# Expert weights loaded and split beside the end of a state-space scan, and that end written out in a new order

## The chip, the cores and the metric

The kernel runs on one core of a Trainium2 chip. The metric is the device time of one execution in microseconds (us); lower is better.

## The reference

The kernel computes one layer over 4 sequences of 1024 tokens with 256 features: a selective state-space scan, then a mixture of 16 experts with 4 picked for each token, each followed by a layer norm. Cut to what matters:

```python
zxbcdt = jnp.einsum('bld,ed->ble', u, W_in)
...
_, ys = lax.scan(step, state0, xs)                 # the scan, 8 heads of 64, 128 states
...
x = _layernorm(x + attn)                           # x1 below
...
shared = _silu_and_mul(x @ shared_gate_up_w.T) @ shared_down_w.T
shared = shared * jax.nn.sigmoid(x @ sgate_w.T)
routing_weights = jax.nn.softmax(x @ gate_w.T, axis=-1)
topk_w, topk_ids = jax.lax.top_k(routing_weights, 4)
def body(acc, ew):
    w13_e, w2_e, e = ew
    coef = jnp.sum(jnp.where(topk_ids == e, topk_w, 0.0), axis=-1)
    return acc + (_silu_and_mul(x @ w13_e.T) @ w2_e.T) * coef[:, None], None
...
x = _layernorm(x + shared + sparse_out)
```

## The kernel before, in words

There are three programs for each engine, one behind the other: `mamba`, `experts` and `combine`. All arithmetic is float32; where it goes through TensorE's faster form (`F32R`), an operand is split in a rounded part (hi, a copy by ScalarE) and the rest (lo, whole minus hi, by VectorE), and a product is three products.

**The scan (`mamba`).** A loop of `STEPS` = 36 steps. Steps 0 to 31 work on one chunk of 128 tokens each; `fills_of` puts other work into them: projections of the next block, and the shared expert for chunks some steps back (`slice_up`: six slices for a pair of chunks; `go_down`: one for a chunk; `add_shared` on VectorE adds it up and SyncE stores the sum). Steps 32 to 35 have no chunk: they only finish the shared expert and the routing of the last block. A block is four chunks. Its routing is `choose` (top 4, and a mask), `weigh`, `rank` (two matmuls over the mask), `add_ranks` and `give_slots`, which gives each token a row in each of its four experts' regions of `x_rows`, a table in DRAM. GpSimd then writes chunk m there with four indirect DMAs (`scatter`, L562), in step m + 7; the last seven chunks come after its loop. `wait_bank` holds a PSUM bank back from one fill until the fill two places before it in `order` has been read.

**Between.** `kept.place` is copied after the last `add_shared` (L1221), and every engine of `experts` starts behind it. SyncE has loaded the weights of 3 experts (`first_loads`, step 28) into a ring of 3 stages, `raw_e`; each further load waits for the split of the expert three before it. Behind the load of expert 3 SyncE writes 16 pad blocks into `x_rows` (L1339). ScalarE splits off hi for all 16 experts (L1471), VectorE lo (L1495, L1499), GpSimd the second lo of experts 11 to 15 (L1365). VectorE also lays out a table of 143 tiles (L1502 to L1522): the expert and the first row of each. It needs two constants from GpSimd (L1357, L1359) and one matmul pair (L1382). TensorE waits for all 16 splits.

**The tiles (`experts`).** 143 tiles of 128 rows: SyncE loads a tile of `x_rows` (L1352), TensorE turns it (L1404), ScalarE and VectorE make hi and lo (L1445, L1527), TensorE goes up (L1391, `we,xT`), ScalarE gates (L1456), VectorE multiplies (L1547), TensorE turns and goes down (L1416, L1391 `we,hTe`), ScalarE scales (L1465), and GpSimd adds the rows to `sums` in DRAM by an indirect DMA (L1373). In a tile's turn ScalarE does `gate(t)`, `copy_hidden(t-1)`, `copy_rows(t+1)`, `emit(t-2)`, and VectorE `hide(t)`, `lo_hidden(t-1)`, `lo_rows(t+1)`, `pick(t)`, in these orders.

**The end (`combine`)** adds the three sums and normalises; it starts when all three engines are through.

## Time and profile before

| | |
|---|---|
| three runs | 1176.12, 1181.20, 1183.33 us |
| the profiled execution | 1185.98 us, of which the span from the first to the last instruction is 1184.2 us |
| TensorE busy | 993.7 us (84%), mean granted clock 0.904 |
| VectorE, ScalarE, GpSimd busy | 746.4, 597.2, 563.1 us |

The profile is of one execution, and its times are from the start of its span. A clock of 1.00 is 2.4 GHz, 0.50 is 1.2 GHz. An instruction's row has its start, its duration, its engine and line, and in brackets how long the engine was idle before it and what released it. A queue named SPq shows the issue of a DMA, not its transfer.

### The profile page before, as it was taken

What the parts mean: (1) busy time and instruction counts of PE and PEld (TensorE: products, weight loads), DVE (VectorE), ACT (ScalarE), POOL (GpSimd) and SP (SyncE); (2) the same over time, 40 slices, a digit from 0 to 9 for tenths busy, and PEclk for the clock granted to TensorE, in tenths of its full rate; (3) what the DMA queues carried; (4) which work ended last, traced back from release to release, by engine and by line L of the source; (5) the groups of instructions that cost most, each with busy time, mean ns of one, the idle gap of its engine ahead of it and who ended that gap; (6) DMA issues with size and microseconds to landing.
All of it is one profiled execution on the core that took longest, in us unless ns stands there. A gap on an engine that the chain in (4) does not pass through costs nothing. (4 is left out here: it accounts for less than half of the span.)

```text
span 1184.2 us, 20115 instructions
## 1 busy us (share of the span) xinstructions
PE 993.7 (84%) x5908; PEld 845.4 (71%) x5908; DVE 746.4 (63%) x2203; ACT 597.2 (50%) x1340; POOL 563.1 (48%) x496
## 2 busy tenths in 40 slices
PE   5379999999999999999999985049999999999700
PEld 4257787778877888877787773039999999999600
DVE  4457688777787676886787453435555555555355
ACT  3456446464556455463654323245555555555414
POOL 0022324454455436353545364227666666667612
PEclk8669899998999899998999888559999999999955
DMA  5000360211011101111113113846777777777585
GB/s 177 24 24 10 106 207 20 73 52 42 33 52 56 65 33 43 40 35 48 35 48 96 42 68 119 223 131 114 120 118 120 120 119 118 120 118 121 71 344 224
DMA packets 84433, 110.25 MB, mean 93 GB/s; under 512 B 12073, under 2 KB 70377, under 8 KB 84201
## 3 DMA queue, kind: packets, MB, share of 16 engines
q0 software_dynamic: 26832, 36.13, 18.4%
q1 hardware_dynamic: 56345, 68.65, 18.2%
q10 hardware_dynamic: 1152, 4.19, 0.9%
q8 instruction: 53, 0.87, 0.3%
q14 instruction: 51, 0.42, 0.1%
HBM read 53.08 MB, written 55.59 MB: 92 GB/s over the span
## 5 line engine op out<-in xcount | busy, mean ns | idle before, releaser
L1373 POOL DMA_INDIRECT sums<-yo,y_row x143 | 222.3, 1555 | 114.2 <-ACT yo L1465 50.7
L1391 PE MATMUL bank<-we,xT 128*128 x858 | 180.2, 346 | 1.6 <-ACT xT L1445 1.6
L562 POOL DMA_INDIRECT x_rows<-x,sloti x128 | 138.2, 1080 | 45.3 <-issue 29.7
L1391 PEld LDWEIGHTS bank<-we,xT 128*128 128x128 f32 x858 | 138.8, 191 | 15.7 <-issue 2.8
L1547 DVE TENSOR_TENSOR hbe<-gse,bank 128x176 f32<-128x176 f32 x143 | 48.4, 338 | 153.7 <-ACT gse L1456 153.7
L1391 PE MATMUL bank<-we,hTe 88*128 x858 | 136.0, 294 | 0.0
L601 PE MATMUL bank<-x1T,sup 128*128 128x256 f32 x704 | 126.1, 303 | 2.9 <-DVE hf L1082 2.9
L1391 PEld LDWEIGHTS bank<-we,hTe 88*128 88x128 f32 x858 | 110.7, 190 | 0.2
L591 POOL TENSOR_TENSOR rstd<-vare,half 128x1 f32<-128x1 f32 x32 | 17.9, 560 | 195.0 <-DVE vare L1207 195.0
L601 PEld LDWEIGHTS bank<-x1T,sup 128*128 128x128 f32 x704 | 103.0, 197 | 10.6 <-DVE hf L1082 4.8
L835 ACT ACTIVATE gs<-bank 128x256 f32<-128x256 f32 x80 | 30.7, 384 | 153.6 <-PE bank L603 153.3
L956 DVE SCALAR_TENSOR_TENSOR xc<-raw,cw,xc 128x512 f32<-128x512 f32 x144 | 99.9, 746 | 9.7 <-ACT xc L803 9.3
L668 PE MATMUL bank<-sdn,hf 128*128 128x256 f32 (+1 forms) x384 | 96.6, 394 | 2.2 <-DVE acc L1074 2.2
L1465 ACT ACTIVATE yo<-bank,chosen 128x256 f32<-128x256 f32 x143 | 67.9, 475 | 48.5 <-issue 45.1
L1456 ACT ACTIVATE gse<-bank 128x176 f32<-128x176 f32 x143 | 45.4, 318 | 91.4 <-PE bank L1391 91.4
L573 POOL TENSOR_TENSOR xs<-xtok,din 128x512 f32<-128x512 f32 x32 | 41.7, 1302 | 94.9 <-ACT xtok L866 94.9
L668 PEld LDWEIGHTS bank<-sdn,hf 128*128 128x128 f32 (+1 forms) x384 | 69.1, 193 | 20.7 <-issue 11.7
L1404 PE MATMUL bank<-ident,xr 128*128 128x128 f32 x286 | 55.6, 277 | 32.5 <-POOL we L1365 32.5
L1082 DVE TENSOR_TENSOR hf<-gs,bank 128x256 f32<-128x256 f32 x80 | 33.5, 418 | 66.6 <-ACT gs L835 66.6
L603 PE MATMUL bank<-x1T,sup 128*128 128x256 f32 x352 | 72.9, 290 | 0.0
L601 PE MATMUL bank<-us,win 128*128 128x512 f32 x192 | 61.0, 443 | 13.8 <-DVE us L945 13.1
L757 PE MATMUL bank<-xdt,E 128*128 128x64 f32 x512 | 66.6, 284 | 2.8 <-DVE E L1129 2.6
(217 smaller groups left out, 2228.6 us busy)
## 6 DMA issues: line engine op xcount, KB each, us to landing
xr<-x_rows SPq DMA_DIRECT2D x143, 132.5 KB, 2.5
ys<-sums SPq DMA_DIRECT2D x24, 512.0 KB, 10.5
sums<-padrow SPq DMA_DIRECT2D x2, 4096.0 KB, 15.9
raw_e<-in_up SPq DMA_DIRECT2D x16, 352.0 KB
uTb<-in_uT SPq DMA_DIRECT2D x8, 512.0 KB, 4.1
ut<-in_u SPq DMA_DIRECT2D x32, 128.0 KB, 2.0
sums<-acc SPq DMA_DIRECT2D x32, 128.0 KB, 1.7
out_dram<-res_c ACTq DMA_DIRECT2D x8, 512.0 KB, 3.5
```

The costliest lines, as they stand in the source:

```text
L562: pool.indirect_dma_start(kept.x_rows, bass.IndirectOffsetOnAxis(ap=sloti[:, m % SLOTS, j:j + 1].bitcast(U32), axis=0), x1[:, m % SLOTS], ...
L601: pe.matmul(out, left(0, d), right(a, d), start=d == 0 and a == 0, stop=False)
L603: mm = pe.matmul(out, left(1, d), right(0, d), start=False, stop=d == KD - 1)
L668: mm = pe.matmul(PO[:, at(i, DM)], hf[0:n, p % 2, f, at(i)], sdn[0:n, f], start=f == 0, stop=f == FG - 1)
L757: mm = pe.matmul(PY[:, at(h, HD)], E[:, h], xdt[:, at(h, HD)], start=True, stop=True)
L956: ins = dve.scalar_tensor_tensor(x, raw[:, g, j:j + BLK], cw[:, g, j:j + 1], x, ALU.mult, ALU.add)
L1373: pool.indirect_dma_start(kept.sums[t % TABLES], bass.IndirectOffsetOnAxis(ap=y_row[:, r:r + 1].bitcast(U32), axis=0), yo[:, t % YO], None ...
L1391: return pe.matmul(out, x[:, a, j * P:(j + 1) * P], we[0:rows].rearrange("p e a n -> p (e a n)")[:, bass.ds(at_col + (b * W + j * width), ...
L1404: mm = pe.transpose(pX[k % 2][:, d * P:(d + 1) * P], xr[:, k % RING, d * P:(d + 1) * P], kept.ident[:])
L1456: act.activation(gs[:, k % 2], pU[k % 2][:, 0:FI], ACT.Silu).then_inc(gs_ready, 1)
L1465: act.activation(yo[:, k % YO], pO[k % 2][:, 0:DM], ACT.Copy, scale=chosen[:, k % RING:k % RING + 1]).then_inc(yo_ready, 1)
L1547: dve.tensor_tensor(hb[:, k % 2], gs[:, k % 2], pU[k % 2][:, FI:2 * FI], ALU.mult).then_inc(h_ready, 1)
```

## The change

The scan's loop ends at step 31, and what steps 32 to 35 held is written out after it, engine by engine. The routing of the last block now comes first: slots, then the rest of the shared expert. GpSimd writes chunk 25 within step 31. The table of tiles, its matmuls and the pad blocks (`Plan`) move from `experts` into this tail, and its constants to GpSimd's start; each expert now has at least one tile, so that tile t never belongs to an expert behind t. The total stays 143.

Each expert has a place of its own in SBUF for its raw weights, and lo is written over them; `we` now holds all lo parts, then all hi parts. The 16 places lie on tiles of the scan, which are ordered anew by when they die. SyncE loads experts 0 to 4, 8 and 9 in steps 28 to 31, and the other nine once chunk 31's `y_made` and `z_made` are there. Experts 0 and 1 are split within the tail, hi of 2 to 5 at its end, lo of 2 to 5 ahead of the tiles, and 6 to 15 behind tiles 0, 1, 3, 4, 6, 7, 9, 10, 12 and 13. For the first 16 tiles TensorE waits for the split of expert t. GpSimd splits nothing any more.

```diff
+GROUP = 8
+AHEAD = 6
+EXPERT_WIDTH = KD * 2 * FI + 2 * DM
...
+    def lay_out(self, dve):
+
+        own, kept = Steps(dve, self.own), self.kept
+        own.done(dve.tensor_tensor(self.cnt[:], kept.place[:], kept.reg0[:], ALU.subtract))
+        own.done(dve.tensor_scalar(self.cnti[:], self.cnt[:], float(P - 1), float(P), ALU.add, ALU.max))
+        own.done(dve.tensor_scalar(self.cnti[:], self.cnti[:], 7, None, ALU.arith_shift_right))
...
+    def spread_out(self, pe, bank):
+
+        pe.wait_ge(self.spread_ready, 4)
+        for j in range(2):
+            mm = pe.matmul(bank[:, j * COLS:(j + 1) * COLS], self.kept.ones[:], self.spread[:, j], start=True, stop=True)
+        mm.then_inc(self.spread_made, 1)
...
+    def write_down(self, dve, bank, width):
+
+        dve.wait_ge(self.spread_made, 1)
+        dve.tensor_scalar(self.table[:, 0], bank[:, 0:COLS], float(NE - 1), float(width), ALU.min, ALU.mult).then_inc(self.table_ready, 1)
+        dve.tensor_scalar(self.table[:, 1], bank[:, COLS:2 * COLS], float(NE * REGION), None, ALU.min).then_inc(self.table_ready, 1)
+        dve.tensor_copy(self.expert[:], bank[:, 0:COLS]).then_inc(self.table_ready, 1)
...
+
+        sp.wait_ge(self.free_ready, 1)
+        for h in range(0, NE, GROUP):
...
+            for value in values:
+                sp.dma_start(self.kept.x_rows[bass.ds(value, P), :], self.kept.padrow[:]).then_inc(self.kept.padded, 16)
 
...
         uTb = sb("uTb", [P, 2, KD, BLK])
         raw = sb("raw", [P, NG, HALO + BLK])
+        us = sb("us", [P, 2, 2, KD, BLK], F32R)
+        xc = sb("xc", [P, 2, NG, BLK])
         win = sb("win", [P, 2, KD, WIDE], F32R)
         wdt = sb("wdt", [P, KD, NH])
         wout = sb("wout", [P, KI, DM])
...
+        EARLY = (0, 1), (2, 3), (4, 8), (9,)
...
                     sp.wait_ge(dt_read, BATCH)
                     sp.wait_ge(ulo_ready, BLOCKS)
                     sp.wait_ge(conv_made, BLOCKS * NG)
-                    first_loads(sp)
+                    sp.wait_ge(z_made, NC - QB)
+                    sp.wait_ge(y_made, NC - QB)
+                    for e in EARLY[n - (NC - QB)]:
+                        weights.load(sp, e)
...
+                if n >= 5:
+                    store_sum(n - 5)
+            sp.wait_ge(y_made, NC)
+            sp.wait_ge(z_made, NC)
+            for e in range(NE):
+                if e not in sum(EARLY, ()):
+                    weights.load(sp, e)
+            store_sum(NC - 5)
+            plan.pads(sp)
+            for m in range(NC - 4, NC):
+                store_sum(m)
...
+            plan.numbers(pool)
...
+                if n == NC - 1:
+                    scatter(NC - 7, range(TOPK))
                 pool.wait_ge(var_ready, n + 1)
                 pool.tensor_tensor(rstd[:], vare[:], half[:], ALU.pow).then_inc(std_ready, 1)
-            for m in range(NC - 7, NC):
+            for m in range(NC - 6, NC):
...
-        def scalar(act):
+            turn_x1(NC - 1)
+            logits(NC - 1)
+            go_down(NC - 4)
+            slice_up(PAIRS - 1, 0)
+            rank(BLOCKS - 1)
+            slice_up(PAIRS - 1, 1)
+            go_down(NC - 3)
+            for f in range(2, FG):
+                slice_up(PAIRS - 1, f)
+            go_down(NC - 2)
+            plan.spread_out(pe, PY)
...
-        def vector(dve):
+            x1_hi(NC - 1)
+            store_logits(NC - 1)
+            act.activation(warm[:], ones[:, 0:1], ACT.Exp)
+            weights_exponents(BLOCKS - 1)
+            slice_silu(PAIRS - 1, 0)
+            slice_silu(PAIRS - 1, 1)
+            act.wait_ge(x1_ready, NC)
+            for e in range(2):
+                weights.split_hi(act, e)
+            for f in range(2, FG):
+                slice_silu(PAIRS - 1, f)
+            for e in range(2, AHEAD):
+                weights.split_hi(act, e)
...
                     hidden(*up)
+            add_shared(NC - 5)
+            x1_lo(NC - 1)
+            choose(BLOCKS - 1)
+            weigh(BLOCKS - 1)
+            add_ranks(BLOCKS - 1)
+            give_slots(BLOCKS - 1)
+            dve.wait_ge(rank_read, BLOCKS)
+            dve.tensor_copy(plan.free[:], kept.place[:]).then_inc(plan.free_ready, 1)
+            hidden(PAIRS - 1, 0)
+            add_shared(NC - 4)
+            hidden(PAIRS - 1, 1)
+            plan.lay_out(dve)
+            weights.split_lo(dve, 0)
+            hidden(PAIRS - 1, 2)
+            add_shared(NC - 3)
+            for f in range(3, FG):
+                hidden(PAIRS - 1, f)
+            weights.split_lo(dve, 1)
+            add_shared(NC - 2)
+            plan.write_down(dve, PY, EXPERT_WIDTH)
             add_shared(NC - 1)
             own.passed(own.n)
-            dve.wait_ge(rank_read, BLOCKS)
-            dve.tensor_copy(kept.place[:], offs[:, 0]).then_inc(kept.place_ready, 1)
+            dve.wait_ge(plan.table_ready, 3)
+            dve.nop(nofuse=True).then_inc(kept.place_ready, 1)
...
         YO = 2 * TABLES
-        W = UP + DOWN
-        raw = sb("raw_e", [P, STAGE, W])
-        we = sb("we", [P, NE, 2, W], F32R)
+        W = EXPERT_WIDTH
+        with ExitStack() as loaded:
+            raw = [loaded.enter_context(nc.sbuf_tensor(f"raw_e{e}", [P, W], F32)) for e in range(NE)]
+        we = sb("we", [P, 2, NE, W], F32R)
 
         def split13(e):
-            return we[:, e, 0, 0:UP], we[:, e, 1, 0:UP], raw[:, e % STAGE, 0:UP]
+            return we[:, 1, e, 0:UP], we[:, 0, e, 0:UP], raw[e][:, 0:UP]
 
...
+        def split_hi(act, e):
+            act.wait_ge(raw_in[e], 32)
+            for (hi, _, whole), ready in ((split13(e), hi13_ready), (split2(e), hi2_ready)):
+                act.copy(hi, whole).then_inc(ready, 1)
+
+        def split_lo(dve, e):
+
+            for (hi, lo, whole), hi_ready, ready in ((split13(e), hi13_ready, lo13_ready), (split2(e), hi2_ready, lo2_ready)):
+                dve.wait_ge(hi_ready, e + 1)
+                dve.tensor_tensor(lo, whole, hi, ALU.subtract).then_inc(ready, 1)
+
+        def split_at(t):
+
+            return [e for e in range(AHEAD, NE) if (e - AHEAD) * 3 // 2 == t]
...
             at_row = {}
-            for e in range(STAGE, NE):
-                sp.wait_ge(lo13_ready, e - STAGE + 1)
-                sp.wait_ge(lo2_ready, e - STAGE + 1)
-                load(sp, e)
-                if e == STAGE:
-                    sp.wait_ge(free_ready, 1)
...
-                        for value in values:
-                            sp.dma_start(kept.x_rows[bass.ds(value, P), :], kept.padrow[:]).then_inc(padded, 16)
+            sp.wait_ge(kept.place_ready, 1)
             sp.wait_ge(table_ready, 2)
...
-            for e in range(BY_POOL, NE):
-                pool.wait_ge(raw_in[e % STAGE], (e // STAGE + 1) * 32)
-                pool.wait_ge(lo2_ready, e)
-                pool.wait_ge(hi2_ready, e + 1)
-                hi, lo, whole = split2(e)
-                pool.tensor_tensor(lo, whole, hi, ALU.subtract).then_inc(lo2_ready, 1)
...
+                if t < NE:
+                    pe.wait_ge(lo13_ready, t + 1)
                 product(pU[k % 2][:, 0:2 * FI], xT[:, k % 2], P, column, 2 * FI, xlo_ready, t).then_inc(u_made, 1)
 
...
             act.wait_ge(kept.place_ready, 1)
-            for e in range(NE):
-                act.wait_ge(raw_in[e % STAGE], (e // STAGE + 1) * 32)
-                for (hi, _, whole), ready in ((split13(e), hi13_ready), (split2(e), hi2_ready)):
-                    act.copy(hi, whole).then_inc(ready, 1)
...
+                for e in split_at(t):
+                    split_hi(act, e)
...
+            for e in range(2, AHEAD):
+                split_lo(dve, e)
...
                 pick(t, t)
+                for e in split_at(t):
+                    split_lo(dve, e)
```

## Rows read from the trace of the kernel before

**Rows 1.** Busy time by stretch: us, then busy us and (instructions) of each engine, TensorE clock, DMA share, GB/s

```profile
core 0: us, PE busy (x) PEld busy (x) DVE busy (x) ACT busy (x) POOL busy (x), PEclk, DMA share, GB/s
740.00:760.00 20.00, 1.33 (x4) 0.98 (x4) 7.04 (x20) 3.37 (x6) 7.67 (x12) 0.50 0.93 212
...
800.00:1120.00 320.00, 317.57 (x2236) 298.99 (x2235) 170.17 (x838) 186.69 (x559) 219.65 (x142) 1.00 0.70 115
```

**Rows 2.** Waits, 690 to 800 us: who waited for what, us in total, times, longest

```profile
PE bank L1404 <- POOL we L1365: 32.5, 1, 32.5
...
DVE ends L1507 <- POOL ones_e L1359: 12.9, 1, 12.9
POOL x_rows L562 <- DVE sloti L1069: 11.8, 1, 11.8
```

**Rows 3.** Timeline, end of the scan: start us, us, engine, instruction [idle before it]

```profile
701.37 1.20 PE L601 MATMUL bank<-x1T,sup 128*128 128x256 f32 x4
...
704.08 3.55 PE L668 MATMUL bank<-sdn,hf 128*128 128x256 f32 x12
...
705.07 0.23 DVE L1022 TENSOR_TENSOR lg<-lg 128x72 f32<-128x72 f32 x1
...
707.59 0.60 DVE L1039 TENSOR_REDUCE mask<-oh 128x64 f32<-128x256 f32 x1
...
711.97 0.33 PE L643 MATMUL bank<-mask,before 128*128 128x64 f32 x2
...
715.22 0.57 DVE L1057 TENSOR_TENSOR offs<-offs,bank 128x16 f32<-128x16 f32 x3
...
723.25 0.62 DVE L1063 TENSOR_TENSOR osl<-oh,rs 128x64 f32<-128x64 f32 x4
...
725.31 0.96 POOL L562 DMA_INDIRECT x_rows<-x,sloti  x1 [11.80 <-DVE sloti L1069]
...
730.83 3.70 ACT L1471 CAST we<-raw_e 128x704 fp32r<-128x704 f32 x6 [8.47 <-DVE place L1221]
```

**Rows 4.** The same timeline, SyncE queue

```profile
733.69 0.38 SPq L1322 DMA_DIRECT2D raw_e<-in_down  x1
735.51 10.07 SPq L1339 DMA_DIRECT2D x_rows<-padrow  x16
...
779.74 32.41 SPq L1352 DMA_DIRECT2D xr<-x_rows  x17
```

**Rows 5.** The same timeline: last x_rows scatter, one VectorE split

```profile
746.68 0.96 POOL L562 DMA_INDIRECT x_rows<-x,sloti  x1 [0.30 <-issue]
...
751.80 0.88 DVE L1495 TENSOR_TENSOR we<-raw_e,we 128x704 fp32r<-128x704 f32 x1
...
752.60 0.68 DVE L1499 TENSOR_TENSOR we<-raw_e,we 88x512 fp32r<-88x512 f32 x1
```

**Rows 6.** DMA issues: count, KB each, median us to landing

```profile
xr<-x_rows SPq DMA_DIRECT2D x143, 132.5 KB, 2.5
...
x_rows<-x,sloti POOLq DMA_INDIRECT x128, 2.8
```

**Rows 7.** Timeline: the first tile, and ScalarE and VectorE in a steady tile

```profile
785.76 0.66 PE L1404 MATMUL bank<-ident,xr 128*128 128x128 f32 x2 [32.48 <-POOL we L1365]
...
804.42 0.47 ACT L1465 ACTIVATE yo<-bank,chosen 128x256 f32<-128x256 f32 x1 [0.34 <-PE bank L1391]
...
804.57 0.21 DVE L1540 SCALAR_TENSOR_TENSOR pair<-xr,expert 128x4 f32<-128x4 f32 x1
...
805.50 0.32 ACT L1456 ACTIVATE gse<-bank 128x176 f32<-128x176 f32 x1 [0.61 <-PE bank L1391]
...
805.85 0.34 DVE L1547 TENSOR_TENSOR hbe<-gse,bank 128x176 f32<-128x176 f32 x1 [1.06 <-ACT gse L1456]
```

**Rows 8.** Busy time by stretch: first tiles, and one stretch of the scan's end

```profile
791.00:794.00 3.00, 2.46 (x10) 1.94 (x9) 1.28 (x5) 1.06 (x3) 0.00 (x0) 0.50 0.16 45
794.00:797.00 3.00, 3.00 (x14) 2.88 (x14) 0.86 (x5) 1.06 (x3) 0.00 (x0) 0.50 0.17 45
722.00:725.00 3.00, 1.52 (x7) 1.40 (x8) 2.04 (x8) 0.36 (x1) 0.00 (x0) 1.00 0.13 44
```

More of the change, by code:

```diff
@@ L158, in build @@
         )
-        scan = mamba(nc, kept, uT, u, w_in, conv_w, conv_b, dt_bias, a_log, d_skip, norm_w, w_out, gate, up, down)
-        rows = experts(nc, kept, up, down)
+        plan = Plan(nc, kept, keep, kept.sem)
+        scan = mamba(nc, kept, plan, uT, u, w_in, conv_w, conv_b, dt_bias, a_log, d_skip, norm_w, w_out, gate, up, down)
+        rows, weights = experts(nc, kept, plan, up, down)
         with nc.Block() as block:
@@ L163, in _ @@
             def _(sp):
-                scan.sync(sp, rows.first_loads)
+                scan.sync(sp, weights)
                 rows.sync(sp)
@@ L178, in _ @@
             def _(act):
-                scan.scalar(act)
+                scan.scalar(act, weights)
                 rows.scalar(act)
@@ L183, in _ @@
             def _(dve):
-                scan.vector(dve)
+                scan.vector(dve, weights)
                 rows.vector(dve)
@@ new lines, in tensor @@
+                until(pe, state_ready, n)
+                at_row = slice(QR * q, QR * q + QR)
+                for j in range(2):
+                    pe.matmul(PD[j][:], csg[at_row, b % 2, k], rows[at_row, k, 4 * j:4 * j + 4],
+                              start=True, stop=True).then_inc(diff_made, 1)
+                fill(early)
+                pe.wait_ge(xtok_ready, n + 1)
+                pe.wait_ge(ulo_ready, B + 1)
+                product(PX[:], lambda a, d: us[:, k, a, d, at(q)], lambda a, d: win[:, a, d, 0:DI]).then_inc(z_made, 1)
@@ L785, in u_hi, with scalar @@
+            slice_up(PAIRS - 1, 0)
[6 more added lines that the diff above has]
+            plan.spread_out(pe, PY)
+            go_down(NC - 1)
+        def scalar(act, weights):
             def u_hi(B):
@@ L1208, in vector @@
[L1208 to L1215 removed]
+                dve.wait_ge(o_made, n + 1)
@@ L1216, in vector @@
+                if q == 2 and n >= 6:
+                    give_slots((n - 6) // QB)
+                until(dve, scattered[n % SLOTS], n // SLOTS * TOPK * 16)
+                dve.tensor_scalar(x1[:, n % SLOTS, YROW:XW], tok_p[:], float(n * P), None, ALU.add)
+                dve.wait_ge(std_ready, n + 1)
+                dve.tensor_scalar(x1[:, n % SLOTS, 0:DM], res[:], mv[:, 0:1], rstd[:], ALU.subtract,
+                                  ALU.mult).then_inc(x1_ready, 1)
                 for up in ups_of(last):
@@ L1327, in sync @@
             at_row = {}
-            for e in range(STAGE, NE):
-                sp.wait_ge(lo13_ready, e - STAGE + 1)
-                sp.wait_ge(lo2_ready, e - STAGE + 1)
-                load(sp, e)
-                if e == STAGE:
-                    sp.wait_ge(free_ready, 1)
-                    for h in range(0, NE, GROUP):
-                        _, values = nc.values_load_multi_w_load_instructions(
-                            free[0:1, h:h + GROUP], [mybir.EngineType.SP], min_val=0, max_val=NE * REGION - P,
-                            skip_runtime_bounds_check_because="a region has 128 rows more than there are tokens")
-                        for value in values:
-                            sp.dma_start(kept.x_rows[bass.ds(value, P), :], kept.padrow[:]).then_inc(padded, 16)
+            sp.wait_ge(kept.place_ready, 1)
             sp.wait_ge(table_ready, 2)
@@ L1522, in vector @@
-            own.done(dve.tensor_copy(expert[:], pO[0][:, 0:COLS]))
-            lo_weights(range(STAGE + 1, NE))
             def lo_rows(t, k):
```

491 lines of the change are left out of this document (224 added, 267 removed).

## The prediction

> **What bounds the kernel now.** I read the table by stretch first: TensorE is full from 800 to 1120 us at clock 1.00, and stands almost still from 740 to 760 us at clock 0.50, while the DMA engines are 93% busy [rows 1]. So the place to look at is the joint between scan and tiles. The waits of that joint give its links: TensorE's first tile waits 32.5 us for the last split, the table's layout waits 12.9 us for a constant that GpSimd makes behind its scatters, and GpSimd waits 11.8 us for the last block's slots [rows 2]. The timeline puts them in order: slots handed to GpSimd at 725.3, the scan's end at 730.8 [rows 3], the pad blocks' issue from 735.5 to 745.6, the first tile's load at 779.7 [rows 4], TensorE's first tile at 785.76 [rows 7]. Loads and splits of thirteen experts fill 733 to 785 us. GpSimd's last scatter was issued at 747.6 [rows 5], so nearly 40 us of the joint belong to the weights alone.
>
> In the tiles TensorE bounds: 142 GpSimd issues in 320 us make 2.25 us a tile [rows 1].
>
> **The scan up to 698 us** keeps its order. Four more loads of 0.54 MB in steps 28 to 30 and one in 31 are issued by SyncE behind the `ut` load of their step and ahead of a sum's store; a step lasts some 18 us, and one such load takes 2.5 us at the 212 GB/s of [rows 1]. I cost them at nothing; if that cover were gone, VectorE's `res` would wait for `ut`, at most 5 us a step. GpSimd's two constants at the start: 0.3 us beside the first loads, nothing.
>
> **Slots first.** The last logits end as the up slice of the tail starts, 701.4. TensorE then does `go_down(28)`, 3.55 at the low clock, one slice, 2.71 (701.37 to 704.08), and the rank's two matmuls, 0.56 to 0.9 [rows 3]: 708.5. VectorE's mask needs 3.12 (705.07 to 708.19) and is ready at 705, so TensorE is the later one. `add_ranks` 1.0, then `give_slots` up to GpSimd's start 2.06 (723.25 to 725.31) [rows 3]: GpSimd gets the slots at 711.6, against 725.3. With TensorE at full clock it would be 709; with another wait of 2 us for ScalarE's exponent, 714. Chunk 25's four scatters fit in step 31, in a wait of 5.6 us before `rstd`, at 1.27 each (0.96 and a gap of 0.30 [rows 5]); chunks 26 and 27 end at 708.7, before the slots.
>
> **The scatters** of the last four chunks took 22.3 us, from 725.31 to 747.64 [rows 3, 5]: again 22.3 from 711.6 is 733.9. Landing takes 2.8 [rows 6]: 736.7. Below that, sixteen at 1.27 without the stretched ones are 20.3; above, landing beside pads and weights, up to 8. Range of the landing 732 to 742.
>
> **What else must be there.** (a) The scan's end. From 711.9 TensorE has five slices, three `go_down` and the table's matmuls left. At full clock that is 16.5 us, at the low one 24; VectorE's layout (3.1) and two splits (1.5 each) lie between the slices and may hold it by 2 us: 728 to 738, I take 732. (b) Pads: SyncE gets `free` at 711.5, reads registers for 1.44 (734.07 to 735.51) and issues for 10.07 [rows 4]: 723. Queued behind it are the stores of chunks 28 to 31, and `add_shared(30)` waits for the store of 28, to some 725 to 728; TensorE's last `go_down` waits for that. It is inside (a). (c) Weights: nine loads, 4.87 MB, issued from 689.5 to 697; at 212 GB/s [rows 1] 23 us, to 713. Expert 5 is the first of them, wanted by ScalarE at 723, and the last is wanted beside tile 13: cover 10 us and more. (d) VectorE's lo of experts 2 to 5, after the scan's end: four times 1.49 (751.80 to 753.28) [rows 5], 732 to 738, ahead of the first rows. So the scatters are late next, by a few us before (a) and (d).
>
> **First tile.** Last landing 736.7, registers 1.44 [rows 4], load 2.5 [rows 6], 0.25 to TensorE: 740.9, against 785.76 [rows 7]. Gain 44.9 (39 to 49).
>
> **Splits beside tiles.** Ten experts, each 1.23 us of ScalarE (six copies in 3.70 [rows 3]) and 1.49 of VectorE, with lo starting when the first hi copy is done. At full clock ScalarE idles 0.61 and VectorE 1.06 us a tile [rows 7]. ScalarE's next gate comes 0.7 late; VectorE starts lo some 0.85 after its `pick`, ends 2.35 after it, and its next `hide` is 1.3 late. That reaches TensorE through `lo_rows`, where 0.2 is in hand: 1.1 us for a split alone. In a pair the second adds 0.75, as lo already starts late: 1.85. The splits of tiles 0, 1 and 3 lie in the stretch at half clock: before, 14 instructions in 3 us against 2236 in 320 [rows 1, 8], so 3.4 us a tile, so ScalarE idles some 1.75 us and VectorE 2.2: the first hides its 1.23, the second's 2.35 is 0.15 late with 0.2 in hand: nothing. Left are one alone (tile 4) and three pairs: 6.7 us. Bounds: 1 (only ScalarE's and VectorE's excess load counts) and 15 (each costs VectorE's whole 1.49). I take 6.7, the working nearest to the rows. The wait for expert t in tile t < 16 has a margin of one tile or more, except for experts 14 and 15, behind tiles 12 and 13; half a us there at most, in the bounds. The loss of GpSimd's five splits is nothing, it was the last wait and is gone; its 48% load in tiles isn't touched. `we` laid anew: same bytes, same matmuls, nothing.
>
> **Sum.** 44.9 less 6.7 is 38.2. The profiled execution took 1185.98 us, 1.8 above its span; it becomes 1147.8. It was 4.8 above the median of the runs; on the median of 1181.2 I forecast 1143.
>
> **Rivals.**
> *Half clock through the splits (1152).* TensorE idles about a us in each of the tiles 4 to 13, and the clock stays at 0.50 to tile 15: eleven more tiles at 3.4 in place of 2.25 are 12.6, splits then hidden: 6 us more, with a late recovery 9. Against it: between 722 and 725 us TensorE was busy for 1.52 of 3 us and was granted 1.00; for it: between 791 and 794, busy 2.46 of 3, it stayed at 0.50, and only after 3.00 of 3 did it rise [rows 8]. The Trainium skill ("TensorE: Matmul & The Clock Gate", A second HAM failure mode: psum-queue depth-cycling) says that small idle gaps between groups of matmuls can swing the clock between its two levels; by that this is the likelier case, by the row of 722 mine is.
> *Half clock for good (slower than before).* The same mechanism, if it doesn't end with the splits: every tile at 3.4 us. 139 tiles times 1.15 are 160 us less 45: about 1296. It decides from some 39 tiles at half clock on. Against it: tiles without a split left TensorE no gap and rose within 12 us of the start [rows 7, 8].
> *A late tail (1155).* Scatters, pads and weights share the DMA engines, which were 93% busy when pads and loads met [rows 1]. Should landings take 8 us, or the chain (a) reach 742 through waits on banks and clock, the first tile starts near 748 to 753: 8 to 12 less.
> *Nearly free splits and an unstretched scatter row (1135).* Splits 2 in place of 6.7, first tile 3 earlier.
> *It doesn't do what it says (1175).* Some wait that I haven't seen keeps the nine late loads to the scan's end at 732: at 2.5 us each they then land up to 755, and expert 5, first of them, splits in front of tile 0 instead of in the tail; most of the gain would still stand unless each also waits for the split before it. Against it: `y_made` and `z_made` of chunk 31 come within step 31, and no stage is used twice.
>
> **How the numbers follow.** Forecast 0.60, half clock through the splits 0.13, late tail 0.14, nearly free splits 0.09, not doing what it says 0.01, half clock for good 0.03. The gain of 39 to 49 less 1 to 15 would span 1133 to 1157 with both ends at once. The rivals at 1135, 1152 and 1155 lie at its edges; a little room around them gives 1131 to 1159, and what is left out is the half of the late tail beyond 1159, the last two cases and little else. A measurement of this kernel can tell about 1% from no change, 12 us: faster takes a result under 1169.4, which the first four cases give, 0.96, less 0.01 for two of them meeting: 0.95; half clock for good gives slower, 0.03; 0.02 is left for within 1%.
>
> **What the profile after would show.** The first x_rows scatter with the last slots near 711.6 and the last near 733; scan's end near 732; the first xr load near 738 and TensorE's first transposes near 741; tiles with a split 1 us longer than their neighbours; clock back at 1.00 some 12 us after the first tile; from tile 15 on 2.25 a tile. Wrong would be: a first tile after 748, an average of the first 16 tiles above 3.5 us, or a scan that ends its step 31 later than 698.8.

## The result, and the profile after

The changed kernel took 1133.2 us (1132.74 to 1137.28), the kernel before 1182.3 beside it: a ratio of 0.962, 95% interval 0.9586 to 0.9653. I had forecast 1143, within 1131 to 1159. Two later measurements of the same changed kernel, on other chips, gave 0.964 [0.957, 0.970] and 0.966 [0.961, 0.971].

The page of the profile after; its execution took 1137.28 us, against 1185.98:

```profile
span 1135.2 us, 20108 instructions
...
PE 986.0 (87%) x5908; PEld 836.1 (74%) x5908; DVE 747.4 (66%) x2207; ACT 594.5 (52%) x1341; POOL 556.5 (49%) x491
```

All engines work as long as before, to within 8 us. What went is idle time at the joint. Of its three waits in [rows 2], VectorE's for a constant is gone, and the longest wait of VectorE behind the scan is now one for a store of a sum; the other two have become these (who waited for what, us in total, times, longest):

```profile
PE bank L1513 <- DMA xr<-x_rows: 6.7, 1, 6.7
...
DVE acc L1205 <- DMA sums<-acc: 3.1, 1, 3.1
POOL x_rows L667 <- DVE sloti L1200: 3.0, 1, 3.0
```

TensorE's first tile waits for rows, no longer for weights. The timeline has the links in order (start us, us, engine, instruction, idle before it); it answers to [rows 3 to 5, 7]:

```profile
693.96 0.41 DVE L1340 TENSOR_SCALAR x<-res,mv,rstd 128x256 f32<-128x256 f32 x1 [0.63 <-POOL rstd L698]
...
696.92 5.14 PE L775 MATMUL bank<-sdn,hf 128*128 128x256 f32 x12
...
703.53 0.33 PE L750 MATMUL bank<-mask,before 128*128 128x64 f32 x2
...
707.22 0.95 POOL L667 DMA_INDIRECT x_rows<-x,sloti  x1 [3.04 <-DVE sloti L1200]
...
707.48 10.14 SPq L214 DMA_DIRECT2D x_rows<-padrow  x16
...
717.67 10.58 SPq L583 DMA_DIRECT2D sums<-acc  x4
...
723.72 0.48 DVE L1205 SCALAR_TENSOR_TENSOR acc<-bank,sg,x 128x256 f32<-128x256 f32 x1 [3.06 <-DMA sums<-acc]
...
727.41 0.48 DVE L1205 SCALAR_TENSOR_TENSOR acc<-bank,sg,x 128x256 f32<-128x256 f32 x1 [2.56 <-PE bank L775]
727.82 5.69 DVE L1453 TENSOR_TENSOR we<-raw_e,we 128x704 fp32r<-128x704 f32 x8
728.11 1.42 POOL L667 DMA_INDIRECT x_rows<-x,sloti  x1 [0.30 <-issue]
...
731.81 3.98 SPq L1476 DMA_DIRECT2D xr<-x_rows  x8
...
734.09 0.66 PE L1513 MATMUL bank<-ident,xr 128*128 128x128 f32 x2 [6.71 <-DMA xr<-x_rows]
```

The first line is the moment from which I count below, **x1**: VectorE starts the last chunk's `x`. Ahead of it the arithmetic stands in the order that it had before; what the change has moved there are loads of weights, the four scatters of chunk 25 and GpSimd's two constants. In the kernel before it is this line:

```profile
698.36 0.47 DVE L1214 TENSOR_SCALAR x<-res,mv,rstd 128x256 f32<-128x256 f32 x1 [0.60 <-POOL rstd L591]
```

Busy time by stretch, columns as in [rows 1]; these answer to [rows 1, 8]:

```profile
722.00:725.00 3.00, 1.55 (x8) 1.17 (x8) 1.13 (x4) 1.57 (x3) 2.39 (x3) 1.00 0.55 157
740.00:743.00 3.00, 2.45 (x12) 1.94 (x12) 2.34 (x8) 2.21 (x5) 0.00 (x0) 0.64 0.19 45
743.00:746.00 3.00, 3.00 (x23) 2.75 (x22) 2.17 (x9) 1.73 (x7) 0.21 (x1) 1.00 0.17 45
...
750.00:760.00 10.00, 9.17 (x62) 7.78 (x61) 8.37 (x29) 7.81 (x21) 7.21 (x5) 1.00 0.63 96
800.00:1070.00 270.00, 268.15 (x1896) 251.84 (x1894) 144.27 (x708) 158.24 (x474) 185.43 (x120) 1.00 0.70 116
```

The granted clock is back at 1.00 before tile 3 and stays there through the splits, though TensorE stands idle 0.83 us in the ten from 750.

### The profile page after: what moved, and what is told of

Same layout as the page of the kernel before. It is cut to its first block and busy times, and to the rows that moved or that the text cites. A ratio compares the mean times of both kernels' runs of the same rounds, so it can differ in the third digit from the quotient of the medians.

```text
span 1135.2 us, 20108 instructions
## 1 busy us (share of the span) xinstructions
PE 986.0 (87%) x5908; PEld 836.1 (74%) x5908; DVE 747.4 (66%) x2207; ACT 594.5 (52%) x1341; POOL 556.5 (49%) x491
## 5 line engine op out<-in xcount | busy, mean ns | idle before, releaser
L667 POOL DMA_INDIRECT x_rows<-x,sloti x128 | 138.3, 1080 | 36.5 <-issue 29.6
L1500 PEld LDWEIGHTS bank<-we,xT 128*128 128x128 f32 x858 | 135.8, 189 | 21.5 <-issue 5.1
L708 PE MATMUL bank<-x1T,sup 128*128 128x256 f32 x704 | 123.9, 299 | 3.3 <-DVE hf L1213 3.3
L949 ACT ACTIVATE gs<-bank 128x256 f32<-128x256 f32 x80 | 30.6, 382 | 154.9 <-PE bank L710 154.6
L775 PE MATMUL bank<-sdn,hf 128*128 128x256 f32 (+1 forms) x384 | 99.0, 401 | 2.4 <-DVE acc L1205 1.5
L775 PEld LDWEIGHTS bank<-sdn,hf 128*128 128x128 f32 (+1 forms) x384 | 70.7, 197 | 21.5 <-issue 12.5
L708 PE MATMUL bank<-us,win 128*128 128x512 f32 x192 | 60.2, 438 | 13.6 <-DVE us L1075 12.9
L710 PE MATMUL bank<-x1T,sup 128*128 128x256 f32 x352 | 71.8, 286 | 0.0
L881 PE MATMUL bank<-wout,ygT 128*128 128x256 f32 x256 | 66.7, 405 | 2.7 <-ACT ygT L1031 2.7
L1259 DVE SCALAR_TENSOR_TENSOR E<-E,gm 128x512 f32<-128x512 f32 x64 | 68.0, 1102 | 1.1
## 6 DMA issues: line engine op xcount, KB each, us to landing
ys<-sums SPq DMA_DIRECT2D x24, 512.0 KB, 10.5
```

The lines of the kernel that those rows point to most:

```text
L667: pool.indirect_dma_start(kept.x_rows, bass.IndirectOffsetOnAxis(ap=sloti[:, m % SLOTS, j:j + 1].bitcast(U32), axis=0), x1[:, m % SLOTS], ...
L708: pe.matmul(out, left(0, d), right(a, d), start=d == 0 and a == 0, stop=False)
L710: mm = pe.matmul(out, left(1, d), right(0, d), start=False, stop=d == KD - 1)
L775: mm = pe.matmul(PO[:, at(i, DM)], hf[0:n, p % 2, f, at(i)], sdn[0:n, f], start=f == 0, stop=f == FG - 1)
L881: mm = pe.matmul(PY[:, 0:DM], ygT[:, at(j)], wout[:, j], start=j == 0, stop=j == KI - 1)
L1259: dve.scalar_tensor_tensor(E[:, 4 * j:4 * j + 4], E[:, 4 * j:4 * j + 4], 1.0, bc(gm[:], 1, [P, 4, P]), ALU.min, ALU.mult).then_inc(M_ready, 1)
```

## The experiments

The scan wanders from run to run by more than most edits here are worth, so each profile is read from x1. Tiles are timed by the start of ScalarE's gate (g0 is tile 0's; g0 to g3 covers the stretch at half clock, g3 to g15 the splits of tiles 3 to 13; those of tiles 0 and 1 lie in g0 to g3). All in us:

| kernel | x1 | x1 to end | first slots scatter | last scatter ends | first load issued | TensorE's first tile | g0 to g3 | g3 to g15 |
|---|---|---|---|---|---|---|---|---|
| before | 698.4 | 485.8 | +27.0 | +49.3 | +81.4 | +87.4 | 9.6 | 27.2 |
| before_again | 697.9 | 483.9 | +27.0 | +49.3 | +82.2 | +87.5 | 9.6 | 27.1 |
| after | 694.0 | 441.2 | +13.3 | +35.6 | +37.9 | +40.1 | 8.1 | 32.1 |
| after_again | 687.4 | 442.7 | +12.8 | +35.3 | +38.1 | +40.4 | 10.5 | 32.1 |
| after_third | 696.1 | 444.2 | +12.5 | +35.0 | +39.8 | +42.1 | 9.5 | 32.1 |
| splits_ahead | 695.7 | 452.5 | +12.1 | +34.6 | +39.5 | +41.8 | 10.0 | 27.2 |
| routing_last | 687.0 | 459.9 | +26.4 | +52.5 | +54.9 | +57.3 | 10.4 | 32.1 |
| loads_late | 686.7 | 457.2 | +12.6 | +36.0 | +42.9 | +55.4 | 9.7 | 32.1 |
| down_after_rank | 686.6 | 445.3 | +10.5 | +32.2 | +39.9 | +42.1 | 9.5 | 32.1 |
| pe_kept_busy | 687.5 | 438.9 | +12.8 | +35.3 | +38.1 | +40.4 | 6.9 | 32.1 |
| both | 689.4 | 437.2 | +10.6 | +31.5 | +33.8 | +38.7 | 6.9 | 32.1 |
| stores_by_scalar | 687.3 | 436.9 | +10.5 | +34.2 | +36.5 | +38.7 | 6.9 | 32.1 |
| splits_held | 685.3 | 441.6 | +11.0 | +35.3 | +37.6 | +39.9 | 10.3 | 32.1 |
| splits_after_rows | 686.1 | 437.4 | +11.0 | +33.2 | +35.4 | +38.2 | 7.9 | 32.1 |

**The two kernels once more.** No edit.

> The kernel before once more, for its trace. In the profile of before chunk 31's x1 was made at 698.4 us (its first scatter at 698.5) and in that of after at 694.0, though the scan up to there has the same order. Theory 1 (chance of the execution: clock stretches of the scan fall otherwise each time): this trace has x1 of chunk 31 anywhere between 692 and 700. Theory 2 (the new places in SBUF or the moved DMAs make the scan faster by 4.4 us): it is at 698.4 within 0.5 again, and every kernel with the new places has it at 694.0.

> The changed kernel once more, as the partner of the other runs on this chip. Ratio to before 0.962 (0.958 to 0.966). Theory 1 of the scan: x1 of chunk 31 between 690 and 698. Theory 2: at 694.0 within 0.5. In both the first slots reach GpSimd 13.2 us after x1 of chunk 31 and TensorE's first tile comes 26.9 us after those slots.

> The changed kernel a third time, as partner on this chip: ratio to before 0.958 to 0.968; from x1 of chunk 31 to the end 441 to 443.5 us; x1 of chunk 31 anywhere between 686 and 696.

x1 came at 698.4 and 697.9 before, at 694.0, 687.4 and 696.1 after, and at 685.3 to 695.7 in the rest, which all have the changed kernel's scan. From x1 to the end the kernels are steady: 485.8 and 483.9 against 441.2, 442.7 and 444.2. So a gain of 42.1 (484.85 less 442.7) belongs to the change. The new kernel's scan reaches x1 earlier in every profile, but two profiles of before are few, and they lie 2 us from the latest of the others. The whole times speak for chance. The kernel before took 1171.5 to 1185.5 us in its runs beside the later kernels, so with 485 us from x1 to the end its scan must wander as widely as the new one's. And the medians of the two kernels differ by 49.1, 41.2 and 38.2 us in the three measurements, 42.8 on average, hardly more than the 42.1 from x1. The first measurement was a lucky one by some 6 us. That the places in SBUF or the moved loads gain a little in the scan isn't ruled out.

The three profiles of the changed kernel differ in what SyncE waits for last, ahead of its first load of rows. In `after` it is this:

```profile
SPq L1467 <- DMA x_rows<-x,sloti: 2.4, 1, 2.4
```

and in the other two, `after_third` for one, this:

```profile
SPq L1467 <- DMA sums<-acc: 1.0, 1, 1.0
```

The latter is the store of the scan's last sum. In `after_third` VectorE had waited 4.62 us for an earlier store, and TensorE's last `go_down` took 5.63 us in place of 3.02; its first load comes 4.8 us behind the last scatter, in `after` 2.3. Rows and scan's end are on a par in this kernel.

**Splits ahead of the tiles, as before.**

```diff
+            for e in range(AHEAD, NE):
+                split_hi(act, e)
             copy_rows(0, 0)
...
-                for e in split_at(t):
-                    split_hi(act, e)
...
-            for e in range(2, AHEAD):
+            for e in range(2, NE):
                 split_lo(dve, e)
```

> All splits of experts 6 to 15 stand ahead of the first tile instead of beside tiles 0 to 13. My theory (VectorE's lo is in series with the first tile): fourteen experts at 1.42 us from 727.8 put the first product at 748, 12.5 to 13.5 us later than in after, and tiles 3 to 15 run at 2.26 us each instead of 2.67, 4.9 us less: 8 us more than after, some 1141 to 1143. Rival (the splits beside tiles cost as much as ahead of them, since TensorE then stays at half clock): within 2 us of after.

1139.9 us, 0.968 [0.961, 0.974], some 6 more than the changed kernel beside it (1133.6), where I expected 8; its profiled execution was the slowest of them, 1150.3. Here TensorE waits for VectorE twice at half clock before its first gate:

```profile
744.84 1.54 PE L1500 MATMUL bank<-we,xT 128*128 x4 [6.66 <-DVE we L1453]
752.76 0.96 PE L1500 MATMUL bank<-we,xT 128*128 x2 [6.38 <-DVE xT L1599]
```

g0 comes at x1 + 58.0, against 43.6, 43.8 and 45.5 in the changed kernel, and g3 to g15 is 4.9 shorter, as long as before: the splits of experts 6 to 15 cost 4.9 us beside tiles, and 12.5 to 14.4 ahead of them. x1 to the end is 452.5, 10 more in this one profile.

**Routing last.** In TensorE's, ScalarE's and VectorE's tail the routing of the last block stands behind slices and `add_shared` again; two sum stores go ahead of the pads, since `add_shared` now needs them first (TensorE's part is shown; a PSUM bank's place in `order` follows it).

```diff
-            go_down(NC - 4)
             slice_up(PAIRS - 1, 0)
+            go_down(NC - 4)
+            for f in range(1, 4):
+                slice_up(PAIRS - 1, f)
             rank(BLOCKS - 1)
-            slice_up(PAIRS - 1, 1)
+            slice_up(PAIRS - 1, 4)
...
```

> The tail in the old order: shared expert's slices first, the last block's rank behind four of them, slots behind the third down product; loads, splits and table as in after. My theory (the scatters of the last four chunks are the late chain): slots come 26 to 27 us after x1 of chunk 31 instead of 13.3, and the whole is 12 to 14 us longer than after, 1145 to 1148. Rival (the weights' places alone made the gain, the scan's end or the pads are as late as the scatters): 0 to 5 us longer.

1150.0 us, 0.978 [0.971, 0.984]. Slots come 13.5 later (+26.4 against +12.9), the first tile 16.4 later, x1 to the end is 17.2 more. The order of the tail is thus worth some 17 of the 42 us (16.4 by the medians, 1150.0 against 1133.6); the rest I put to the weights, though the table of tiles and the pads moved with them, and no run takes them apart. The difference between 13.5 and 16.4 I had not expected. It lies in GpSimd's issues (the timeline of this kernel):

```profile
715.59 2.88 DVE L1456 TENSOR_TENSOR we<-raw_e,we 128x704 fp32r<-128x704 f32 x4
...
715.96 3.36 POOL L669 DMA_INDIRECT x_rows<-x,sloti  x1 [1.68 <-issue]
...
719.62 0.96 POOL L669 DMA_INDIRECT x_rows<-x,sloti  x1 [0.30 <-issue]
...
724.68 5.73 DVE L1456 TENSOR_TENSOR we<-raw_e,we 128x704 fp32r<-128x704 f32 x8
725.94 3.31 POOL L669 DMA_INDIRECT x_rows<-x,sloti  x1 [0.30 <-issue]
```

An issue takes 0.96 us when VectorE splits nothing; these two, begun as VectorE had just started several lo splits in a row, took over 3.

**Nine loads behind pads and stores.** SyncE issues the late weights last.

```diff
-            for e in range(NE):
-                if e not in sum(EARLY, ()):
-                    weights.load(sp, e)
             store_sum(NC - 5)
             plan.pads(sp)
             for m in range(NC - 4, NC):
                 store_sum(m)
+            for e in range(NE):
+                if e not in sum(EARLY, ()):
+                    weights.load(sp, e)
```

> The nine weights that after loads at chunk 31's y_made are issued behind the last store of the scan instead; all else as in after. The measure is the time from x1 of chunk 31 to the end of the span (after 441.2, after_again 442.7, before 485.8 and 483.9). My theory (SyncE's queue is in order and the first rows stand behind 4.87 MB of weights): 18 issues take 7 us from 728, the weights drain in 16 to 23, the first rows land 13 to 19 us later than in after: 455 to 461. Rival (the rows pass the weights, or weights are wanted so late that nothing waits): only the 7 us of issue: 446 to 449.

1151.4 us, 0.976 [0.973, 0.980]. Rows are asked for some 4 us later (+42.9), and TensorE gets them 12.5 us after the issue, in place of 2.3:

```profile
729.58 7.25 SPq L1476 DMA_DIRECT2D xr<-x_rows  x8
...
742.09 0.66 PE L1513 MATMUL bank<-ident,xr 128*128 128x128 f32 x2 [23.53 <-DMA xr<-x_rows]
```

The median load of rows from 725 to 760 us landed after 9.6 us, in the changed kernel after 2.3. Rows queue behind weights issued ahead of them. The store of chunk 27 shows it the other way round: right behind the nine loads, in the changed kernel, it landed 13.9 us after its issue, and here, ahead of them, after 1.7. So issuing the nine loads before the slots are there is worth 14.5 us by itself (457.2 less 442.7).

**Slots earlier still.** `go_down(NC - 4)` moves behind the rank's two matmuls.

```diff
-            go_down(NC - 4)
             slice_up(PAIRS - 1, 0)
             rank(BLOCKS - 1)
+            go_down(NC - 4)
```

> TensorE does the down product of chunk 28 behind the last rank instead of ahead of it (5.1 us at half clock in after). My theory (slots are the head of the late chain): rank is ready at x1 + 7, slots reach GpSimd when its own eight scatters are through, at x1 + 10.3 instead of 13.2, and all behind comes 2.9 us earlier: 438 to 440 from x1 of chunk 31 to the end. Rival (the scan's end, 0.3 us ahead of the last scatter in after, takes over at once): less than 1 us gained.

1133.0 us, 0.961 [0.957, 0.964]. The slots come 2.3 earlier and the last scatter 3.1, and nothing is gained (445.3): the first load stays at +39.9, as the scan's end is now later than the rows. The rival named above, less than 1 us gained, is what came.

```profile
707.62 16.70 SPq L583 DMA_DIRECT2D sums<-acc  x4
...
717.23 0.48 DVE L1205 SCALAR_TENSOR_TENSOR acc<-bank,sg,x 128x256 f32<-128x256 f32 x1 [8.18 <-DMA sums<-acc]
...
717.86 5.60 PE L775 MATMUL bank<-sdn,hf 128*128 128x256 f32 x12 [6.55 <-DVE acc L1205]
```

The store of chunk 28 is issued 2.7 us sooner than in the changed kernel (x1 + 21.0 against 23.7) and lands no sooner: VectorE resumes at x1 + 30.6, there at 29.8. TensorE, idle 6.55 us, then runs the last `go_down` in 5.60 in place of 3.02. The mechanism of my late tail is in this kernel: a landing of over 9 us, and chain (a) held by it and by the clock. Its size is not: the first tile comes at x1 + 42.1, some 740.4 by the x1 of before, where the rival had 748 to 753. `after_third` has the same, smaller still.

**TensorE kept at work.** 24 products of constants ahead of the first tile.

```diff
+            for i in range(WARM):
+                pe.matmul(pX[1][:, 0:P], kept.ident[:], kept.ones[:], start=True, stop=True)
             turn_rows(0, 0)
```

> 24 matmuls of constants, whose result nobody reads, stand in TensorE's idle 6.7 us ahead of the first tile. My theory (the first tiles cost what the half clock costs): granted clock 1.00 from the first tile on, first gate 1 us earlier, gates 0 to 3 in 7.5 to 8 us (2.26 a tile and the splits of tiles 0 and 1, which now show) instead of 8.1 and 10.5, in all 1.5 to 3.5 us less: 438 to 441. Rival (the splits of tiles 0, 1 and 3 cost as much as the clock gives): within 0.7 of after.

1130.4 us, 0.960 [0.956, 0.963]. With the clock at 1.00 in the first tiles g0 to g3 is 6.9 in place of 8.1 to 10.5, and g0 comes 1 us sooner than in `after` and `after_again`: 438.9, 3.8 less than the changed kernel's mean. That gain rests on the profiles; the whole times can't tell it, as the ratio's interval overlaps those of the changed kernel (0.962, 0.964, 0.966). Here are the changed kernel and this one in the stretch up to the first tile:

```profile
731.00:734.00 3.00, 0.00 (x0) 0.00 (x0) 2.51 (x4) 0.00 (x0) 0.14 (x1) 0.65 0.36 93
734.00:737.00 3.00, 2.30 (x8) 1.94 (x9) 0.42 (x1) 0.37 (x1) 0.00 (x0) 0.50 0.86 238
```

```profile
722.00:728.00 6.00, 5.85 (x51) 5.54 (x50) 5.65 (x9) 0.00 (x0) 2.42 (x4) 1.00 0.42 127
...
731.00:734.00 3.00, 2.40 (x15) 1.99 (x15) 2.94 (x11) 2.79 (x7) 0.00 (x0) 1.00 0.15 47
```

**Both, and the store of chunk 28 ahead of the pads.**

```diff
+            store_sum(NC - 4)
             plan.pads(sp)
-            for m in range(NC - 4, NC):
+            for m in range(NC - 3, NC):
```

> The down product behind the rank, TensorE kept busy, and the store of chunk 28 issued ahead of the pad blocks instead of behind them, so that VectorE's wait of 3.1 us for it goes. If both theories hold their gains add: 5 to 7 us less than after from x1 of chunk 31 to the end, 435 to 437. If the scan's end was the next limit, this run still gains, down_after_rank alone doesn't.

1127.6 us, 0.956 [0.954, 0.959], the lowest ratio of all: 5.4 less than `down_after_rank` and 2.9 less than `pe_kept_busy` beside it. From x1 it is 437.2, 5.5 less than the changed kernel, as the sum of both theories had it. So an earlier row of slots gains nothing by itself, and brings 1.7 beside `pe_kept_busy` (438.9) once the scan's end comes earlier too. The wait has moved to the store of 29, issued at 710.55:

```profile
710.55 9.81 SPq L584 DMA_DIRECT2D sums<-acc  x3
...
719.53 0.48 DVE L1207 SCALAR_TENSOR_TENSOR acc<-bank,sg,x 128x256 f32<-128x256 f32 x1 [5.31 <-DMA sums<-acc]
...
719.67 8.55 PE L1541 MATMUL bank<-ones,ident 128*128 128x128 f32 x48 [3.22 <-DVEq L1369]
```

It lands by x1 + 30.2 again. TensorE's constants begin at half clock, take 8.55 us in place of 5.6, and now hold the first tile themselves: rows issued at +33.8, first tile at +38.7.

**Stores on ScalarE's queue.** Both edits above, 30 products, and the last four stores of sums issued by ScalarE, so that they stand behind no pad block's issue (ScalarE's part is shown).

```diff
+            store_sum(act, NC - 4)
             for f in range(2, FG):
                 slice_silu(PAIRS - 1, f)
+            store_sum(act, NC - 3)
             for e in range(2, AHEAD):
                 weights.split_hi(act, e)
+            store_sum(act, NC - 2)
+            store_sum(act, NC - 1)
```

> As both, but the stores of chunks 28 to 31 are issued by ScalarE, on a DMA queue of its own, not by SyncE behind weights and pads; 30 constant matmuls keep TensorE busy. In both, the store of chunk 29 landed 9 us after its issue and VectorE waited 5.3 us for it, and in down_after_rank 8.2 us for that of chunk 28. My theory (each store waits for what stands ahead of it in its own queue): the stores land 2 to 4 us after issue, no wait of VectorE for them over 1 us, the scan's end at x1 + 28. Rival (the DMA engines themselves are full until x1 + 30, whatever the queue): the waits stay. VectorE's eight splits then fall on GpSimd's last scatters. If these engines disturb each other, as the two scatter issues of 3.3 us beside splits in routing_last suggest, the last scatter ends 2 to 4 us later than x1 + 31.5; if not, at x1 + 31.5. The span from x1 to the end: 433 to 437.

1125.8 us, 0.9575 [0.952, 0.963]; 436.9 from x1, the same as `both`. The store of 29, issued at 707.41 on a queue of its own, was waited for until 716.64:

```profile
707.41 0.33 ACTq L559 DMA_DIRECT2D sums<-acc  x1
...
716.64 0.48 DVE L1208 SCALAR_TENSOR_TENSOR acc<-bank,sg,x 128x256 f32<-128x256 f32 x1 [3.84 <-DMA sums<-acc]
```

That is x1 + 29.3. In four kernels the awaited store was issued at x1 + 20.1 to 23.7, on two queues, and VectorE resumed at x1 + 29.3 to 30.6. The queue of SyncE is thus not what holds it; the traffic of weights, pads and rows ahead of it is, as far as these runs tell. `loads_late` tells the share of the nine late weights, as there they come behind the stores:

```profile
710.26 5.47 SPq L583 DMA_DIRECT2D sums<-acc  x3
...
714.91 0.48 DVE L1205 SCALAR_TENSOR_TENSOR acc<-bank,sg,x 128x256 f32<-128x256 f32 x1 [2.23 <-DMA sums<-acc]
```

VectorE resumes 4.6 us after the issue of the store of 28, and 5.5 to 7.0 after it in the three profiles of the changed kernel and in `pe_kept_busy`, which issue it at the same place. Most of the delay is thus left without the weights. No run leaves the pads out, so the share of pads and of rows stays open. The Trainium skill ("DMA: Bandwidth & Descriptors", Queues, rings and completion order) says that a DMA's increment lands only after every earlier write of the same DMA engine, across its queues. The 9.2 us agree with it: ScalarE's queue held nothing else, since its store before this one had landed.

**Splits held back.** The same kernel, with VectorE's lo splits of experts 2 to 5 behind the scatters: first by a semaphore of GpSimd's own, then by the landing of chunk 31's scatters.

```diff
             for m in range(NC - 6, NC):
                 scatter(m, range(TOPK))
+            pool.nop(nofuse=True).then_inc(plan.rows_out, 1)
...
+            dve.wait_ge(plan.rows_out, 1)
             for e in range(2, AHEAD):
                 split_lo(dve, e)
```

> As stores_by_scalar, but VectorE waits with the lo parts of experts 2 to 5 until GpSimd has issued its last scatter. If VectorE's splits disturb GpSimd's issues: the last scatter ends at x1 + 31.5 here, 2 to 4 us earlier than in stores_by_scalar, and no scatter issue is over 1.5 us from the 5th on. If not: the same scatter times in both. The span is 433 to 438, as the splits (5.7 us) are then in series ahead of the first tile.

1127.7 us, 0.957 [0.952, 0.962]. It did not hold them, so it tells nothing of its question:

```profile
716.05 5.69 DVE L1458 TENSOR_TENSOR we<-raw_e,we 128x704 fp32r<-128x704 f32 x8
...
717.22 3.35 POOL L667 DMA_INDIRECT x_rows<-x,sloti  x1 [0.30 <-issue]
```

GpSimd's increment came while its last scatter was still to be worked on. TensorE's constants ended at 722.75 and its first tile came at 725.15, a gap of 2.40 us, and g0 to g3 is 10.3. The clock fell only within the first tile, not in the gap:

```profile
725.00:727.00 2.00, 1.24 (x7) 1.01 (x8) 0.42 (x1) 0.37 (x1) 0.00 (x0) 1.00 0.95 262
727.00:730.00 3.00, 2.45 (x10) 1.99 (x9) 1.91 (x7) 1.88 (x4) 0.00 (x0) 0.53 0.41 120
```

In the second form:

```diff
+            dve.wait_ge(kept.scattered[(NC - 1) % (2 * QB)], NC // (2 * QB) * TOPK * 16)
             for e in range(2, AHEAD):
                 split_lo(dve, e)
```

> The version with the stores on ScalarE's queue, and one wait more: VectorE's lo splits of experts 2 to 5 (5.69 us) wait until the scatters of chunk 31 have landed. The version that held them by a semaphore of GpSimd's own did not hold them: they began at 716.05 while the last two scatters were still to be issued at 717.22, and the last issue took 3.35 us. Theory 1: VectorE's splits are what stretches GpSimd's indirect-DMA issues. Then no issue of the last sixteen with four chunks takes over 1.5 us, the last one ends near x1 + 31.5 to 33 in place of 34.2 to 35.3; the splits run from some x1 + 34 to 40, the first tile's lo comes 1 to 3 us late, and x1 to end is 437 to 440, no gain on balance. Rival 2: it is the landing traffic (pads, weights) that stretches them, whatever VectorE does: then one or two issues of 1.5 to 3.4 us stay near the row's end, and x1 to end is 440 to 443.

1132.4 us (1124.4 to 1135.7), 0.960 [0.958, 0.963]; the profiled execution, 1125.2, was one of the two shortest of six.

```profile
717.00 0.96 POOL L666 DMA_INDIRECT x_rows<-x,sloti  x1 [0.30 <-issue]
...
718.26 0.96 POOL L666 DMA_INDIRECT x_rows<-x,sloti  x1 [0.30 <-issue]
...
720.74 5.70 DVE L1456 TENSOR_TENSOR we<-raw_e,we 128x704 fp32r<-128x704 f32 x8 [2.98 <-DMA x_rows<-x,sloti]
```

The last two issues take 0.96 each; beside the splits the same two took 1.52 and 2.50 in `stores_by_scalar`, and the last took 3.35 in `splits_held`. The one long issue left, 1.70 us at 704.75, lies beside the lone split of 704.13. Theory 1 held: VectorE's splits stretch GpSimd's issues. It also held that nothing is won (437.4 against 436.9), for the splits now stand in front of the first tile's lo.

One thing in this profile goes against `pe_kept_busy`. The constants ran up to the first tile without a gap (to 724.38, the tile came at 724.22), and still the clock fell, for some 3 us, while TensorE waited in the first tiles:

```profile
724.00:727.00 3.00, 1.68 (x11) 1.15 (x10) 2.78 (x5) 0.37 (x1) 0.00 (x0) 1.00 0.86 245
727.00:730.00 3.00, 2.45 (x10) 2.20 (x11) 2.13 (x7) 1.78 (x4) 0.00 (x0) 0.68 0.09 19
```

g0 to g3 is 7.9 here, against 6.9.

## Why the prediction was right, and where its sizes were off

In the profiled pair the execution became 48.7 us shorter (1185.98 less 1137.28), and I had summed 38.2. The surplus of 10.5 divides so: 4.4 from the scan, 2.4 at the first tile, 4.0 in the tiles, and 0.3 taken back outside the span.

**Scan up to 698.** 4.4 earlier (698.36 less 693.96), which I had at nothing. It changes by up to 9 us between profiles of one kernel, so this part is luck as far as the whole times tell; the four new loads of the steps 28 to 31 cost nothing that shows.

**Slots first.** With the 4.4 put back, every time up to the scatters is the forecast one: slots at 707.22 are 711.6, as forecast. The sixteen scatters lasted 22.3, and ended at 733.9. The wait I took TensorE for was the right one: `go_down` then `rank`, on which VectorE waits. That its terms add up so well is in part luck: `go_down` took 5.14 at the low clock, 1.6 more than my 3.55, and the slice behind it 1.7, the clock being back at 1.00, where I had 2.71.

**The landing: mis-sized by 2.4.** I counted 2.8 for landing from the end of the last issue, then 1.44 for registers, 2.5 for the load, 0.25 to TensorE: 7.0. It took 4.6: 2.28 to the load's issue and 2.28 more to TensorE. I had set the landing behind the end of the issue, but the view gives it from the issue, and the last one began 1.42 before its end, so that it landed 1.5 behind it in place of 2.8; the other 1.1 is less than I gave for registers and for the load. First tile gain: 47.3 from x1, against 44.9; on the means of all profiles 46.6.

**Scan's end.** Forecast 732, got 727.9 + 4.4 = 732.3. The wait for the store of 28 was there, 3.1 us, and inside (a) as said. Wrong was the order of the two: I had the scatters late next by a few us, and in two of three profiles SyncE's last wait is for the scan's end. I had left out that the store of the last sum must land too, 1.7 us from its issue (x1 + 34.0 to 35.7): with it and the shorter landing of the scatters, the 4.7 us that I saw between 732 and 736.7 are 1.4. `down_after_rank`, with its scatters 3.1 earlier and no gain, shows the same.

**Nine loads.** Cover held: TensorE waited for no split, and the store behind the nine loads landed at 709.5 (713.9 with the 4.4 put back), where I had them through at 713. `loads_late` shows what hangs on it: 14.5 us, by a mechanism I hadn't priced, rows queued behind weights.

**Splits beside tiles: 4.9, not 6.7.** Every group of three tiles with two splits costs 1.2 us more than three plain ones (g3 to g6 is 7.98, g6 to g9 8.03, against 6.80). A pair cost 1.2 where I had 1.85. The gates say where: the first one behind a split comes 0.5 late, the next 0.5 and the third 0.25, and I had 1.1 for the first split. Tile 4 was no case by itself: the clock was back before tile 3, so tiles 3 and 4 were the fourth such pair. In the profiled pair only 2.7 of it show from the first tile to the end (401.1 against 398.4), since g0 to g3 was 1.5 shorter and the rest 0.8. In the other two profiles of the changed kernel that stretch is 402.3 and 402.1, and in the second of before 396.4: 2.7 was luck, the means differ by 4.4.

On x1 to end the gain is 42.1, against 38.2 forecast: on the means 1.7 of the 3.9 are the first tile's and 2.3 the tiles'. The time of 1133.2 lies nearest to the rival of nearly free splits (1135), but its mechanism didn't occur: the splits cost 4.9, what came of that rival is its earlier first tile, 2.4 us of its 3, with the scan's chance on top. One reading was wrong without consequence: GpSimd's 48% is its share of the whole span; in the tiles it was busy for 219.65 of 320 us [rows 1], 69%.

**Rivals.** *Half clock through the splits* and *for good*: the clock was 1.00 from 743 us on with TensorE busy 9.17 of 10. Three profiles, none with it. The rule I named from the Trainium skill ("TensorE: Matmul & The Clock Gate", A second HAM failure mode) made it the likelier case; here the row of 722 was the better guide. *Late tail*: not in this profile; about 2 us of it in `after_third` (first load at +39.8) and in `down_after_rank` (+39.9), nowhere its 8 to 12. *It doesn't do what it says*: no.

## What to carry to other kernels

When a chain is shortened at a joint, list what else must be there by then, with its slack; here the next chain was level with it, so that shortening one alone gained nothing, and shortening both did. Keeping TensorE's clock up in the first tiles gained too, by the profiles. The place of large loads in a queue counts twice: for their own arrival and for everything issued behind them. Take a gain from a fixed point inside the profile when the part ahead of it wanders more than the edit is worth, and count a transfer's landing from where the profile counts it.

## What the runs showed of the hardware

**VectorE's splits hold GpSimd's indirect DMAs.** Over all 14 profiles, of the last sixteen x_rows issues of a kernel those with no lo split beside them (162) took 0.95 to 0.97 us, every one. Of the 62 beside a lo split, which reads two operands in SBUF, somewhat over half were longer, 1.09 to 3.36, and the others were not. So a split is what stretches them, but not each does; what decides isn't shown. In the changed kernel's tiles the issues of 1.55 us became 2.29 and 2.16 beside the splits of tiles 3 and 4, and stayed at 1.55 beside the six later ones:

```profile
748.03 1.49 DVE L1453 TENSOR_TENSOR we<-raw_e,we 128x704 fp32r<-128x704 f32 x2 [0.81 <-ACT we L1447]
...
748.10 2.29 POOL L1487 DMA_INDIRECT sums<-yo,y_row  x1 [0.65 <-issue]
```

The Trainium skill ("SBUF — State Buffer", Who interferes with whom) says that a VectorE instruction with two SBUF inputs contends with a GpSimd instruction that reads SBUF, and infers that descriptor generation, which writes, is left alone. For indirect DMAs the second half doesn't hold in these rows; they agree with the first as far as an indirect DMA's issue counts as an instruction that reads SBUF, which no run here shows.

**Transfers wait for those issued ahead of them.** A store of 128 KB, whose median is 1.7 us from issue to landing, kept VectorE waiting until 5.5 to 9.6 us after its issue behind weights and pads, 9.2 of them on a queue of its own, and landed after 13.9 right behind the nine loads. Loads of rows took 9.6 behind weights in place of 2.3.

**The clock at the first tiles.** TensorE idle for 0.83 of 10 us within the tiles left it at 1.00. After 6.71 us without work it was 0.50 in the first tiles (g0 to g3 8.1). After a gap of 2.40 us in `splits_held` it was still 1.00 as the first tile began and fell within it (10.3); after one of 0.61 us in `stores_by_scalar` it stayed at 1.00 (6.9). Where constants led up to the first tile without a gap it stayed at 1.00 in `pe_kept_busy` and `both` (6.9), but not in `splits_after_rows` (7.9). So work ahead of the first tile helps, but doesn't settle it by itself; what else decides isn't shown.
